# Routing of the first layer: steps at other points of the first batch, a chunk's numbers by one comparison and a scaled copy, the blocks' experts found on 79 partitions

## The chip, the cores and the metric

The kernel runs on one core of a Trainium2 chip. The metric is the device time of one launch in microseconds (us). The core has five engines with queues of their own, each of which works its instructions off in program order: TensorE (PE; its weight loads are PEld), VectorE (DVE), ScalarE (ACT), GpSimd (POOL) and SyncE (SP), which here issues transfers. Semaphores order one against another.

## The reference

Input x is 8 batches of 256 tokens with 256 features. There are two layers, and each adds to x the product of an attention and silu of a feed-forward part, both of the normalised x. The change touches only the routing of layer 0's feed-forward part, a mixture of experts:

```python
t = xf * jax.lax.rsqrt(jnp.mean(xf * xf, axis=-1, keepdims=True) + EPS) * norm_w   # 2048 tokens x 256
logits = t @ gate_w.T + gate_b                                                     # 16 experts
vals, idx = jax.lax.top_k(logits, 4)
gates_k = jax.nn.softmax(vals, axis=-1)
```

Each token goes to its 4 best experts, where two matmuls and an activation are applied, and the four outputs are added with the gates as weights. Attention of layer 0 has 32 query heads and 8 key heads of 8 elements, causal, over 256 tokens.

## The kernel before

Layer 0 walks over the 8 batches; each is an attention. In batches 1 to 7 the experts run beside it, twelve blocks of 128 rows in each of batches 1 to 6 and seven in the last (79 in all): a row of a block is a token that chose the block's expert, fetched by GpSimd with an indirect transfer. In batch 0, where no block is known yet, the routing runs beside the attention. Layer 1 follows, and the change doesn't touch it.

Each engine has its own generator `attention()` and its own `routing()`, and `weave` interleaves them: after tick n of attention the engine issues as many steps of the routing as `ROUTE_AT[n]` says. The order in each queue is thus written out by hand, and an engine that waits in a routing step holds back all attention behind it. Ticks of attention: 0 normalise x (VectorE), 1 turn xn (TensorE) and copy xnT (ScalarE), 2 QKV and rotate of the first half, 3 rotate of the second, 4 to 7 the turning of q (four times), 8 that of k, 9 to 32 the 24 fills of row scores, each with a row maximum on VectorE over a ring of four banks, 33 the turning of the maxima and their sending to the shift rows, 34 to 65 the key scores (24 fills of 3 to a group of heads and one empty tick behind each group; fill f is at tick 34 + 4(f // 3) + f % 3) over two banks, each with an exp on ScalarE. The first context is computed behind fill 13 (tick 51), and the exp of fill 12 waits for it; turned contexts and VectorE's normalising are at ticks 57, 61, 67 and 68, the second context is at tick 66, the output projection at 69.

The routing's steps: weigh 16 tiles of x by norm_w (VectorE, L908) and scale them (ScalarE, L694); store t (SyncE); for each of four pairs of batches turn t (TensorE L446, copied by ScalarE L701) and score (L457); `choose` (VectorE, top four and the mask, L868 to L879); count (TensorE L468 to L473); `place` (VectorE L883 to L900: the row of each token and expert, then the lane and block number of that row); sixteen chunks, one for each 128 tokens; and at the end `block_tokens` (L929) and `name_experts` (L839 to L842), which finds the expert of each block on one partition. A chunk is made by VectorE: `numbers`, which holds the token's number at the block it goes to (four instructions of 79 columns, L921), and `lanes`, a one-hot of its lane (512 columns, L923). TensorE multiplies the two (L481) into one bank. There are four buffers for each, so VectorE makes chunk c only when chunk c - 4 has been used (`onehot_used`). When all sixteen are in, GpSimd gathers the rows of the first two blocks.

With `ROUTE_AT` as it was, VectorE and ScalarE weigh and scale four tiles at tick 0, four at each of the ticks 2 to 4; choose is at tick 8, place at 34, VectorE's chunks at 44, 48, 52 and 56, TensorE's use of them at 48, 52, 56 and 60.

Of the kernel before, what the change touches and what calls it, by code (L numbers as in the profile page):

```python
# [37 lines left out]
def build(nc, a, out):  # L38
# [4 lines left out]
    with ExitStack() as ctx:  # L43
# [28 lines left out]
        m["block_no"] = sb("block_no", [1, BLOCKS])  # L72
# [61 lines left out]
CONSTS = 22  # L134
# [25 lines left out]
def layer0(nc, a, m, t_rows, y_rows, s_rows):  # L160
# [13 lines left out]
    ROUTE_AT = {0: 1, 1: 1, 2: 2, 3: 2, 4: 1, 5: 1, 8: 1, 14: 1, 34: 1, 44: 1, 48: 1, 52: 1, 56: 1, 60: 1}  # L174
    with ExitStack() as ctx:
        def sb(name, shape, dt=F32):
# [10 lines left out]
                           "t_turned", "t_cols", "logit_psum", "mask_bf", "counted", "placed", "places",  # L187
                           "lanes_made", "onehot_used"] + counts)
# [33 lines left out]
        expert_no = sb("expert_no", [1, BLOCKS])  # L222
# [22 lines left out]
        ended = work[0:1, 2:7, :].rearrange("p n i -> p (n i)")[:, 0:BLOCKS * E].rearrange("p (n e) -> p n e", e=E)  # L245
# [12 lines left out]
        places_f = work[:, 5, P:2 * P].rearrange("p (w n k) -> p w n k", w=2, n=NT)  # L258
        lane_of = work[:, 1, 0:NT * TOPK // 2].bitcast(F16).rearrange("p (n k) -> p n k", n=NT)
# [5 lines left out]
        ROUTE_STEPS = 2 * (B // 2) + 3 + CHUNKS // 4 + 1  # L265
# [3 lines left out]
        def _(sp):  # L269
# [3 lines left out]
            for c in range(0, NT // CH, 2):  # L273
# [11 lines left out]
                          (m["block_no"][:], a["block_no"]), (m["token_no"][:], a["token_no"]),  # L285
# [6 lines left out]
            def routing():  # L292
                for pair in range(B // 2):
                    for u in range(2):
                        n = (2 * pair + u) * QT
                        sp.wait_ge(s["t_made"], n + QT)
                        sp.dma_start(t_rows.rearrange("(i p) d -> p i d", p=P)[:, n:n + QT, :],
                                     t[:, n:n + QT, :]).then_inc(stored[u], 16)
# [138 lines left out]
        def _(pe):  # L437
            pe.wait_ge(s["consts_in"], 16 * CONSTS)

            def routing():  # L440
# [19 lines left out]

                for pair in range(B // 2):
# [218 lines left out]
        def _(act):  # L680
# [1129 lines left out]
```

## Time and profile before

| | |
|---|---|
| median of 3 runs | 1166.3 us (1165.63 to 1167.18) |
| profiled execution, its own time | 1169.29 us |
| span of the profile | 1167.5 us |
| TensorE / VectorE / ScalarE / GpSimd busy | 1008.6 / 685.9 / 436.9 / 222.4 us |
| mean granted clock of TensorE | 0.958 |

The median is that of plain runs; the profile is of one execution, and its times count from the start of the span. The first batch lies in the first 130 us. In lists of instructions a line such as "x16" is a run of sixteen merged ones, its second number the time from the start of the first to the end of the last. What stands in brackets is the idle time of the engine before it and what ended it.

### The profile page before, as it was taken

The page shows a single profiled execution, that of the slowest core. Times are in us where ns is not written, and L with a number is a line of the kernel's source. Part 1 is how long each engine was busy: PE and PEld are TensorE (multiplying, and loading weights), DVE is VectorE, ACT ScalarE, POOL GpSimd, SP SyncE. Part 2 cuts the span into 40 slices and gives each one's busy share as a digit, 9 for nine tenths or more (in the row PEclk, how much of TensorE's full clock was granted, in tenths as well). Part 3 has the DMA queues.
Part 4 walks back from the last instruction along what each step waited for, and adds up shares of the span by engine and source line. Part 5 has one row for each costly group of instructions (what it writes and reads, how often), then busy time and mean ns, then how long its engine had stood idle before and what let it go on. Part 6 is the DMA issues. An engine that isn't in the chain of part 4 may idle for free. (4 is left out here: it accounts for less than half of the span.)

```text
span 1167.5 us, 18570 instructions
## 1 busy us (share of the span) xinstructions
PE 1008.6 (86%) x5202; PEld 640.3 (55%) x5203; DVE 685.9 (59%) x1804; ACT 436.9 (37%) x950; POOL 222.4 (19%) x398
## 2 busy tenths in 40 slices
PE   2877799899899899899899897369999999999997
PEld 1634355455455455455465463146667666676665
DVE  4399382582582482483483481557667676676862
ACT  1304135335335335335335334123344433444333
POOL 4001121121121121121121114222222122121000
PEclk9578799999999999999999999779999999999999
DMA  8530011110110110110110114111110111101000
GB/s 308 197 144 5 25 46 36 39 45 31 43 45 29 45 45 28 45 45 28 45 44 29 45 37 141 44 41 34 32 37 23 40 32 31 37 23 40 19 10 10
DMA packets 35503, 59.13 MB, mean 51 GB/s; under 512 B 7058, under 2 KB 29586, under 8 KB 34962
## 3 DMA queue, kind: packets, MB, share of 16 engines
q0 software_dynamic: 7584, 21.96, 6.8%
q1 hardware_dynamic: 26258, 23.18, 6.0%
q10 hardware_dynamic: 1632, 13.63, 3.0%
q8 instruction: 14, 0.23, 0.1%
q14 instruction: 15, 0.12, 0.0%
HBM read 41.26 MB, written 16.91 MB: 50 GB/s over the span
## 5 line engine op out<-in xcount | busy, mean ns | idle before, releaser
L1043 DVE TENSOR_SCALAR expert_work<-bank 128x256 f32<-128x256 f32 x79 | 33.5, 425 | 201.2 <-PE bank L646 198.3
L646 PE MATMUL bank<-large,expert_work 128*128 x316 | 149.0, 594 | 0.0
L748 ACT ACTIVATE shared<-bank 128x512 f32<-128x512 f32 x192 | 111.6, 598 | 80.1 <-PE bank L591 43.7
L1013 DVE TENSOR_REDUCE nmax<-bank 128x2 f32<-128x512 f32 (+1 forms) x192 | 119.2, 683 | 1.6 <-PE bank L537 1.6
L364 POOL COPY rows_no<-block_tokens 128x1 uint32 (+1 forms) x79 | 18.8, 238 | 510.9 <-PE bank L627 425.6
L784 ACT ACTIVATE expert_work<-expert_work 128x256 f32<-128x256 f32 x79 | 33.0, 417 | 193.5 <-DVE expert_work L1043 193.5
L1419 PE MATMUL bank<-xnT,large 128*128 128x256 f32 (+1 forms) x384 | 92.9, 382 | 0.0
L368 POOL DMA_INDIRECT rows_in<-normed_rows,rows_no x79 | 80.8, 1023 | 20.6 <-issue 18.0
L666 PE MATMUL bank<-w,expert_work 128*128 x316 | 83.2, 386 | 0.0
L646 PEld LDWEIGHTS bank<-large,expert_work 128*128 128x128 f32 x316 | 57.5, 190 | 42.4 <-issue 39.3
L540 PE MATMUL bank<-kT,qT 128*128 128x512 f32 x128 | 70.4, 565 | 3.6 <-DVE nmax L1013 2.6
L1419 PEld LDWEIGHTS bank<-xnT,large 128*128 128x128 f32 (+1 forms) x384 | 66.0, 182 | 12.5 <-issue 3.3
L589 PE MATMUL bank<-qT,kT 128*128 128x512 f32 x128 | 63.8, 499 | 9.8 <-DMA shift<-nmaxT 6.1
L1501 ACT ACTIVATE p<-bank 128x512 f32<-128x512 f32 x96 | 54.7, 595 | 35.3 <-PE bank L1369 25.8
L1531 ACT ACTIVATE htanh<-bank,s_gate 128x256 f32<-128x256 f32 (+1 forms) x48 | 22.7, 472 | 107.7 <-PE bank L1419 107.5
L1652 DVE TENSOR_REDUCE nmax<-bank 128x2 f32<-128x512 f32 (+1 forms) x96 | 60.3, 683 | 2.4 <-PE bank L1326 1.6
L1253 POOL DMA_INDIRECT large<-expert_rows,rows_no x56 | 57.1, 1019 | 9.6 <-issue 3.1
L666 PEld LDWEIGHTS bank<-w,expert_work 128*128 128x128 f32 x316 | 54.0, 191 | 5.8
L798 ACT ACTIVATE expert_work<-bank 128x256 f32<-128x256 f32 x79 | 30.3, 384 | 70.9 <-PE bank L666 69.8
L591 PE MATMUL bank<-shift,step 128*128 128x512 f32 x128 | 52.5, 410 | 0.0
L1431 PE MATMUL bank<-large,hid 128*128 128x256 f32 (+1 forms) x192 | 48.9, 383 | 0.0
L1251 POOL TENSOR_TENSOR ready<-ready 128x1 f32<-128x1 f32 x56 | 11.8, 210 | 193.2 <-DVE nmax L1652 51.9
(251 smaller groups left out, 2075.1 us busy)
## 6 DMA issues: line engine op xcount, KB each, us to landing
expert_rows<-expert_work SPq DMA_DIRECT2D x79, 128.0 KB, 1.8
large<-in_w ACTq DMA_DIRECT2D x2, 4096.0 KB, 18.9
w<-in_w ACTq DMA_DIRECT2D x2, 2048.0 KB, 10.1
attention_rows<-s_sb SPq DMA_DIRECT2D x9, 256.0 KB, 2.2
large<-attention_rows SPq DMA_DIRECT2D x9, 256.0 KB, 2.9
normed_rows<-w SPq DMA_DIRECT2D x8, 256.0 KB, 6.3
out_x<-dout SPq DMA_DIRECT2D x8, 256.0 KB, 2.2
shift<-nmaxT SPq DMA_DIRECT2D x96, 6.0 KB
```

Of the source, the lines that this page charges most:

```text
L368: nc.gpsimd.indirect_dma_start(rows_in[:, u, :], None, t_rows, bass.IndirectOffsetOnAxis(rows_no[:, u:u + 1], 0)).then_inc(gathered[u], 16)
L540: pe.matmul(o[:], qT[:, hj, P:T], kT[:, hj // 4, 2 * u - 2:2 * u, :], start=True, stop=False)
L589: pe.matmul(o[:], kT[:, h, g % 4, 0:P], qT[:, 4 * h + 2 * u:4 * h + 2 * u + 2, :], start=True, stop=False)
L591: ins = pe.matmul(o[:], m["step"][:], m["shift"][:, g % 2, 2 * u:2 * u + 2, 0:T], start=False, stop=True)
L646: ins = pe.matmul(HB[:], rowsT[:, c * P:(c + 1) * P], w1[:, c, bass.ds(e * 2 * I, 2 * I)], start=False, stop=(c == KC - 1))
L666: ins = pe.matmul(YB[:, 0:D], actT[:, c * P:(c + 1) * P], w2[:, c, bass.ds(e * D, D)], start=False, stop=(c == KC - 1))
L748: act.activation(dst, S[f % 2][:], ACT.Exp, scale=float(HD0) ** -0.5).then_inc(s["probs"], 1)
L1013: V.tensor_reduce(dst, src, AX.X, ALU.max, negate=True).then_inc(s["row_max"], 1)
L1253: nc.gpsimd.indirect_dma_start(rows[:, c, :], None, y_rows, bass.IndirectOffsetOnAxis(rows_no[:, c:c + 1], 0)).then_inc(s["rows_in1"], 16)
L1419: ins = pe.matmul(HIDDEN[c % 2][0:r, n * T:(n + 1) * T], w[:, k, c * P:c * P + r], xnT[:, k, :], start=(k == 0), stop=(k == KC - 1))
L1501: act.activation(dst.rearrange("p j q -> p (j q)"), S[f_ % 2][:], ACT.Exp, scale=float(HD1) ** -0.5).then_inc(s["probs1"], 1)
L1652: V.tensor_reduce(dst, src, AX.X, ALU.max, negate=True).then_inc(s["row_max1"], 1)
```

## The change

At the start all sixteen tiles are weighed and scaled in two steps (ticks 0 and 1) ahead of the turning and scoring, which TensorE now begins at tick 2, behind QKV: turnings are at the ticks 2, 3, 4 and 8, scorings at 2, 3, 6 and 10. ScalarE copies the turned t at the ticks of the scorings. choose is at tick 20, count (and ScalarE's issue of the load of w2) at 24, place at 33. VectorE's chunks stand at 38, 44, 50 and 62; ScalarE's new copies at the same ticks; TensorE's use of them at 44, 50, 62 and 66; block_tokens at 66.

A chunk's `numbers` is now one comparison of 4 x 79 columns with the block numbers (a broadcast operand) on VectorE, and a copy with the token's number as its scale on ScalarE. TensorE waits for both. The blocks' experts are found by one comparison of 16 columns on 79 partitions and one sum in `place`, a transpose on TensorE at tick 38, and a minimum on VectorE ahead of chunk 8. The constant `block_no` goes.

```diff
-CONSTS = 22
+CONSTS = 21
...
-    ROUTE_AT = {0: 1, 1: 1, 2: 2, 3: 2, 4: 1, 5: 1, 8: 1, 14: 1, 34: 1, 44: 1, 48: 1, 52: 1, 56: 1, 60: 1}
+    ROUTE_AT = {0: 1, 1: 1, 2: 2, 3: 2, 4: 1, 6: 1, 8: 1, 10: 1, 20: 1, 24: 1, 33: 1, 38: 1, 44: 1, 50: 1, 62: 1, 66: 1}
...
-        places_f = work[:, 5, P:2 * P].rearrange("p (w n k) -> p w n k", w=2, n=NT)
-        lane_of = work[:, 1, 0:NT * TOPK // 2].bitcast(F16).rearrange("p (n k) -> p n k", n=NT)
+        place_of = work[:, 5, P:P + P // 2].bitcast(F16).rearrange("p (w n k) -> p w n k", w=2, n=NT)
+        reached = work[0:BLOCKS, 5, P + P // 2:P + P // 2 + E]
+        expert_no = work[0:BLOCKS, 5, P + P // 2 + E:P + P // 2 + E + 1]
...
-        ROUTE_STEPS = 2 * (B // 2) + 3 + CHUNKS // 4 + 1
+        ROUTE_STEPS = 2 + 2 * (B // 2) + 3 + CHUNKS // 4 + 1
...
@@ SyncE, routing() @@
-                for pair in range(B // 2):
-                    for u in range(2):
-                        n = (2 * pair + u) * QT
+                for w in range(2):
+                    for b in range(B // 2 * w, B // 2 * w + B // 2):
+                        n = b * QT
                         sp.wait_ge(s["t_made"], n + QT)
...
@@ TensorE, routing() @@
+                yield
+                yield
                 for pair in range(B // 2):
                     turn(pair)
                     yield
...
                 ins.then_inc(s["counted"], 1)
                 yield
                 yield
+                pe.wait_ge(s["experts_found"], 2)
+                pe.transpose(TB[0:1, 0:BLOCKS], expert_no, m["ident"][0:BLOCKS, 0:BLOCKS]).then_inc(s["experts_turned"], 1)
                 yield
                 for c in range(CHUNKS):
                     pe.wait_ge(s["lanes_made"], c + 1)
+                    pe.wait_ge(s["numbers_made"], c + 1)
...
@@ ScalarE, routing() @@
+                for w in range(2):
+                    for n in range(NT // 2 * w, NT // 2 * w + NT // 2):
+                        act.wait_ge(s["weighted"], n + 1)
+                        act.activation(t[:, n, :], t[:, n, :], ACT.Copy, scale=mr[:, 2, n:n + 1]).then_inc(s["t_made"], 1)
+                    yield
                 for pair in range(B // 2):
-                    for u in range(2):
-                        for i in range(QT):
-                            n = (2 * pair + u) * QT + i
-                            act.wait_ge(s["weighted"], n + 1)
-                            act.activation(t[:, n, :], t[:, n, :], ACT.Copy,
-                                           scale=mr[:, 2, n:n + 1]).then_inc(s["t_made"], 1)
                     yield
...
-                for _ in range(ROUTE_STEPS - 2 * (B // 2)):
-                    yield
+                yield
+                yield
+                for c in range(CHUNKS):
+                    act.wait_ge(s["eq_made"], c + 1)
+                    part = numbers[:, c % 4].rearrange("p k l -> p (k l)")
+                    act.activation(part, part, ACT.Copy, scale=m["token_no"][:, c:c + 1]).then_inc(s["numbers_made"], 1)
+                    if c % 4 == 3:
+                        yield
+                yield
...
@@ VectorE, place() @@
-                dve.tensor_copy(lane_of, places[:, 0]).then_inc(s["placed"], 1)
-                dve.tensor_copy(places_f, places).then_inc(s["placed"], 1)
-                dve.wait_ge(s["placed"], 2)
+                dve.tensor_copy(place_of, places).then_inc(s["placed"], 1)
+                V.tensor_scalar(reached, end[0:BLOCKS, :], m["token_no"][0:BLOCKS, 0:1], None,
+                                ALU.is_le).then_inc(s["experts_found"], 1)
+                dve.wait_ge(s["placed"], 1)
+                dve.wait_ge(s["experts_found"], 1)
+                V.tensor_reduce(expert_no, reached, AX.X, ALU.add).then_inc(s["experts_found"], 1)
...
@@ VectorE, routing() @@
-                for pair in range(B // 2):
-                    for u in range(2):
-                        for i in range(QT):
-                            n = (2 * pair + u) * QT + i
-                            dve.scalar_tensor_tensor(out=t[:, n, :], in0=x[:, n, :], scalar=mr[:, 0, n:n + 1],
-                                                     in1=norm_w, op0=ALU.subtract, op1=ALU.mult).then_inc(s["weighted"], 1)
-                    yield
+                for w in range(2):
+                    for n in range(NT // 2 * w, NT // 2 * w + NT // 2):
+                        dve.scalar_tensor_tensor(out=t[:, n, :], in0=x[:, n, :], scalar=mr[:, 0, n:n + 1], in1=norm_w,
+                                                 op0=ALU.subtract, op1=ALU.mult).then_inc(s["weighted"], 1)
+                    yield
+                for _ in range(2 * (B // 2)):
                     yield
...
                     if ch >= 4:
                         dve.wait_ge(s["onehot_used"], ch - 3)
-                    for k in range(TOPK):
-                        V.tensor_scalar(numbers[:, ch % 4, k, :], m["block_nos"][:], places_f[:, 1, ch, k:k + 1],
-                                        m["token_no"][:, ch:ch + 1], ALU.is_equal, ALU.mult)
+                    if ch == 8:
+                        dve.wait_ge(s["experts_turned"], 1)
+                        V.tensor_scalar(m["block_expert"][:], TB[0:1, 0:BLOCKS], float(E - 1), None,
+                                        ALU.min).then_inc(s["experts_known"], 1)
+                    V.tensor_tensor(numbers[:, ch % 4], m["block_nos"][:].unsqueeze(1).broadcast_to([P, TOPK, BLOCKS]),
+                                    place_of[:, 1, ch, :].unsqueeze(2).broadcast_to([P, TOPK, BLOCKS]),
+                                    ALU.is_equal).then_inc(s["eq_made"], 1)
...
-                name_experts()
                 yield
```

## Rows read from the trace of the kernel before

**Rows 1.** Timeline, row maxima: start us, us, engine, line, operation, out<-in, count [idle before]

```profile
59.32 0.42 DVE L868 TENSOR_TENSOR logits<-bank,s_sb 128x256 f32<-128x256 f32 x1
...
64.53 3.67 DVE L1013 TENSOR_REDUCE nmax<-bank 128x4 f32<-128x512 f32 x6
...
66.91 1.81 PE L470 MATMUL bank<-ctx_sb 128*128 128x240 bf16 x15
...
69.84 10.86 DVE L1013 TENSOR_REDUCE nmax<-bank 128x4 f32<-128x512 f32 x18 [1.64 <-PE bank L537]
```

**Rows 2.** Timeline of TensorE (PE), key scores, contexts and chunks

```profile
83.92 0.76 PE L589 MATMUL bank<-qT,kT 128*128 128x512 f32 x1 [2.77 <-DMA shift<-nmaxT]
...
89.71 0.47 PE L589 MATMUL bank<-qT,kT 128*128 128x512 f32 x1
...
93.98 0.48 PE L481 MATMUL bank<-expert_work,rows_in 128*128 128x79 f16 x8
...
95.69 1.06 PE L557 MATMUL bank<-shared,v 128*32 128x512 f32 x8
...
103.05 0.33 PE L481 MATMUL bank<-expert_work,rows_in 128*128 128x79 f16 x4
...
106.45 0.33 PE L481 MATMUL bank<-expert_work 128*128 128x79 f16 x4 [1.12 <-DVE expert_work L923]
...
112.23 0.33 PE L481 MATMUL bank<-expert_work 128*128 128x79 f16 x4 [1.12 <-DVE expert_work L923]
...
116.67 1.93 PE L557 MATMUL bank<-shared,v 128*32 128x512 f32 x8 [0.69 <-ACT shared L748]
```

**Rows 3.** Windows, 1 us: busy PE, PEld, DVE, ACT, POOL; granted clock; DMA share; GB/s

```profile
35.00:36.00 1.00, 1.00 (x6) 0.70 (x5) 0.98 (x4) 0.81 (x3) 0.00 (x0) 0.54 0.80 336
...
89.00:90.00 1.00, 1.00 (x3) 0.42 (x3) 1.00 (x4) 0.70 (x2) 0.00 (x0) 0.66 0.00 0
...
106.00:107.00 1.00, 0.55 (x7) 0.55 (x8) 1.00 (x5) 0.00 (x0) 0.00 (x0) 0.88 0.00 0
```

**Rows 4.** Timeline of the start, all engines

```profile
17.26 4.53 POOL L381 CAST shift<-w 128x384 fp32r<-128x384 f32 x8
...
18.79 2.63 DVE L908 SCALAR_TENSOR_TENSOR w<-x,mean_rstd,w 128x256 f32<-128x256 f32 x4
...
20.88 1.70 ACT L694 ACTIVATE w<-w,mean_rstd 128x256 f32<-128x256 f32 x4
...
24.76 0.60 ACT L719 ACTIVATE xnT<-bank 128x512 f32<-128x512 f32 x1 [2.17 <-PE bank L495]
...
25.90 1.96 PE L457 MATMUL bank<-w 128*128 128x16 f32 x16 [1.17 <-ACT w L701]
...
27.70 4.52 PE L504 MATMUL bank<-w_qkv,xnT 128*128 128x384 f32 x8
...
38.06 3.26 DVE L908 SCALAR_TENSOR_TENSOR w<-x,mean_rstd,w 128x256 f32<-128x256 f32 x8
```

**Rows 5.** Timeline of TensorE, turning and scoring of pair 1

```profile
34.79 1.92 PE L446 MATMUL bank<-ident,w 128*128 128x128 f32 x8 [2.56 <-ACT w L694]
...
36.49 3.48 PE L457 MATMUL bank<-w 128*128 128x16 f32 x16
```

**Rows 6.** Timeline of VectorE, from place to the naming of the experts

```profile
81.72 0.40 DVE L883 TENSOR_TENSOR ctx_sb<-bank,ctx_sb 128x256 f32<-128x256 f32 x1
...
87.14 0.94 DVE L921 TENSOR_SCALAR expert_work<-block_nos,expert_work,token_no 128x79 f16<-128x79 f16 x4
...
87.99 0.69 DVE L923 TENSOR_TENSOR rows_in<-lane_no,expert_work 128x512 f16<-128x512 f16 x1
...
112.75 1.45 DVE L839 TENSOR_TENSOR expert_work<-last_block,block_no 1x1264 f32<-1x1264 f32 x1
```

**Rows 7.** Timeline, first gather and its first use

```profile
114.69 1.12 POOL L368 DMA_INDIRECT rows_in<-normed_rows,rows_no  x1 [0.16 <-issue]
...
131.05 0.64 PE L627 MATMUL bank<-ident,rows_in 128*128 128x128 f32 x2
```

More of the change, by code:

```diff
@@ L186, in layer0 @@
                            "cleared", "shaped", "scaled", "vec", "weighted", "t_made", "stored_even", "stored_odd",
-                           "t_turned", "t_cols", "logit_psum", "mask_bf", "counted", "placed", "places",
-                           "lanes_made", "onehot_used"] + counts)
+                           "t_turned", "t_cols", "logit_psum", "mask_bf", "counted", "placed",
+                           "lanes_made", "eq_made", "numbers_made", "experts_found", "experts_turned", "onehot_used"] + counts)
         GATES_LATER = 12
@@ L244, in layer0 @@
         scratch = work[:, 1, :].rearrange("p (n e) -> p n e", e=E)
-        ended = work[0:1, 2:7, :].rearrange("p n i -> p (n i)")[:, 0:BLOCKS * E].rearrange("p (n e) -> p n e", e=E)
         spare, taken = ctx_sb[:].rearrange("p i n -> p (i n)"), [0]
@@ L284, in _ @@
                           (upto.rearrange("p e f -> p (e f)"), a["upto"].rearrange("p e f -> p (e f)")),
-                          (m["block_no"][:], a["block_no"]), (m["token_no"][:], a["token_no"]),
+                          (m["token_no"][:], a["token_no"]),
                           (m["lane_no"][:], a["lane_no"]), (m["block_nos"][:], a["block_nos"])]
@@ L292, in routing @@
             def routing():
-                for pair in range(B // 2):
-                    for u in range(2):
-                        n = (2 * pair + u) * QT
+                for w in range(2):
+                    for b in range(B // 2 * w, B // 2 * w + B // 2):
+                        n = b * QT
                         sp.wait_ge(s["t_made"], n + QT)
                         sp.dma_start(t_rows.rearrange("(i p) d -> p i d", p=P)[:, n:n + QT, :],
-                                     t[:, n:n + QT, :]).then_inc(stored[u], 16)
-                    yield
+                                     t[:, n:n + QT, :]).then_inc(stored[b % 2], 16)
                     yield
                 sp.wait_ge(s["shaped"], 1)
-                for _ in range(ROUTE_STEPS - 2 * (B // 2)):
+                for _ in range(ROUTE_STEPS - 2):
                     yield
@@ L709, in routing @@
                     act.dma_start(w2[:, k, :], a["w2"][k * P:(k + 1) * P, :]).then_inc(s["experts_in"], 16)
-                for _ in range(ROUTE_STEPS - 2 * (B // 2)):
-                    yield
+                yield
[7 more added lines that the diff above has]
+                yield
             def batch(b, first, pairs, blocks):
@@ L834, in gates @@
                     c.link(V.tensor_reduce(m["gates"][:, :, k], scratch, AX.X, ALU.add))
-            def name_experts():
-                c = Chain(dve, s["places"])
-                c.link(V.tensor_tensor(ended, end[0:1, :].unsqueeze(1).broadcast_to([1, BLOCKS, E]),
-                                       m["block_no"][:].unsqueeze(2).broadcast_to([1, BLOCKS, E]), ALU.is_le))
-                c.link(V.tensor_reduce(expert_no[:], ended, AX.X, ALU.add))
-                V.tensor_scalar(m["block_expert"][:], expert_no[:], float(E - 1), None, ALU.min).then_inc(s["experts_known"], 1)
             def find_stats():
```

5 lines of the change are left out of this document (1 added, 4 removed).

## The prediction

> **What bounds the kernel now.** I read the page first: its slices show that the first tenth of the span differs from the rest, and the diff touches only that part. Then I read the timeline of each engine up to 135 us, the waits there, and windows of one microsecond for the granted clock. The profiled execution took 1169.3 us, its span 1167.5, against the median of 1166.3; I add the sum to the median, for the 3.0 us between them stay.
>
> The first batch has three parts. Up to 59 us TensorE works through its queue: QKV, and the turning and scoring of four pairs of batches for the routing, mixed with the turning of q and k. From 59.3 to 80.7 VectorE is the bound [rows 1]: choose 5.2 us (59.32 to 64.53), then 24 row maxima, about 0.605 us each from one start to the next (18 in 10.86), with one idle of 1.64 us in which TensorE was counting. From 83.92 (I call this K) to 116.67 TensorE and ScalarE hand each other 24 fills of key scores over two banks, and each fill has one exp. In that stretch TensorE also does the one-hot chunks. There the reader should see that the first four and the next four chunks find their data ready, and that the last eight don't: TensorE stands idle 1.12 us ahead of one chunk after the other until VectorE has made it [rows 2]. Six fills from 83.92 to 89.71 are 0.96 us each, six from 89.71 to 93.98 are 0.71 each. The granted clock explains it: half (1.2 GHz) up to about 89.3, full (2.4 GHz) after, and half again from 106.7, after TensorE had been nearly idle for three microseconds; the same happens at 35.5 after the idle ahead of 34.79 [rows 3].
>
> **The start (ticks 0 to 10).** VectorE now issues all sixteen weighings ahead of rotate. Four of them take 2.63 us while GpSimd casts, eight take 3.26 later, without it [rows 4]: 0.64 against 0.40 us each. The GpSimd work now lies beside all sixteen, so I take 0.64: the eighth ends at 24.0, the sixteenth at 29.1 (25.3 if the slowing ended at once). ScalarE scales eight tiles where it scaled four ahead of the copy of xnT (0.40 us each), but it then only follows VectorE: eighth done at 24.5, xnT done at 25.1, where it was done at 25.4. QKV starts at 25.2 instead of 27.7, because the turning and scoring of pair 0 (21.9 to 27.7) no longer stand ahead of it; they come behind. rotate starts at 29.1 and ends near 35.4, 2.6 us earlier than now, and this is worth nothing by itself, since q's turn is not reached before 40 us.
>
> TensorE's queue from 25.2 is then: QKV 4.5 (as now, across both clocks; 3 to 5.2 are my bounds, by the ratio of a scoring at full, 1.96, and at half clock, 3.48), four turnings of 1.7 = 6.9 and three scorings of 3.4 at half clock = 10.2 [rows 5], one of 2.6 partly at full clock (1.96 in [rows 4]), five turnings of q and k at 0.87, half of a pair's turning, = 4.4, one wait of 1.2 ahead of the third scoring (ScalarE copies q and then two halves of tT), and fills 0 to 2 at 0.8 = 2.4. Sum 32.2: the third maximum can start at 57.5. From there VectorE has 22 maxima, 13.3, choose, 5.2, an idle behind choose while TensorE counts and fills (2.45 us of counting at half clock, of which 1.81 are a row of [rows 1], and 0.9 for the fill, less four maxima that are already waiting, 2.4: 1.0), and 0.5 because a fill at half clock (0.72) is slower than a maximum. That is 77.5, against 80.70. **Stage one gains 3.2.** With QKV at half clock throughout and all scorings slow it gains 1.5; with QKV at full clock 4.7.
>
> **The key part.** All times count from K, which moves with stage one. VectorE has place (from K-2.2 [rows 6]), now with one cast of 0.2 less and the two small ones for the experts more (some 0.15 net): its first comparison starts at K+3.4. A chunk is now one comparison of 316 elements instead of four of 79 (0.94 together), and the unchanged lanes of 512 elements at 0.69. A pass of 512 at 0.69 scales to 0.49 for 316, 0.40 from start to start; with 0.60 for the lanes a chunk is 1.0 instead of 1.45. Bounds: 0.9 (if it ran at twice the rate) and 1.2. Sixteen chunks give VectorE 7.2 us back; the naming of the experts on one partition, 3.1 us from 112.75 [rows 6], goes too, but it hid beside key scores and is worth 0 on the path. The new transpose is about 0.2 on TensorE, behind fill 3.
>
> What is added is sixteen copies on ScalarE: four tiles of 256 take 1.70 [rows 4], so 0.45 each for 316, 1.9 per four. They stand in ScalarE's queue between exps, and each waits for its comparison. I follow the four places:
> - Behind fill 3 (tick 38): its exp ends at about K+4.7 (four fills of 0.96, the exp of 0.6 by the page's costliest groups, the hand-over). The fourth comparison ends at K+6.9, the copy at K+7.5, exp 4 at K+8.1 instead of K+5.7. Fill 6 needs it: it starts at K+8.1 where it was K+5.8. Loss 2.3.
> - Behind fill 8 (tick 44): VectorE may write chunk 4 only when TensorE has used chunk 0, at K+10.4, so the comparison of chunk 7 ends at K+14.0, its copy at K+14.5, exp 9 at K+15.1. Exps 9 and 10 and fill 11 wait behind it: fill 11 at K+15.1 where it was K+9.5. Loss 3.3 more.
> - Behind fill 12 (tick 50): exp 12 waits for the first context anyway (four ticks of matmuls from 95.69), so the comparisons are hidden; only the copies stand in the way: 1.1 to 1.9.
> - In exchange chunks 8 to 15 no longer stall TensorE: 103.05 to 106.78 and 110.14 to 112.56, together 6.1, become 1.2. With it fill 18 is at K+26.9 (was K+23.3).
> - Behind fill 21 (tick 62) chunks 8 to 11 are used and the copies 12 to 15 wait for the comparisons behind them: the last ends 3.7 after that use, exps 22 and 23 after it, so the second context starts at K+35.2 where it was K+32.75 [rows 2].
> So with the clock as before in between **2.5 us are lost**. To this comes the clock: the idle at K+11.9 to 15.1 is 3.2 us, longer than those behind which it fell, so three fills at 0.25 more and a part of the first context (eight of its matmuls are 1.06 at full and 1.93 at half clock [rows 2]) are slow: 1.6. Against this the last six fills, at half clock now, may be at full: 0 to 1.5, I take 0.4, as ScalarE's waits break TensorE up there as well. **Loss 3.7**, range 1 to 6.
>
> Chunks 12 to 15 now come behind the second context, beside ScalarE's copy of it, a wait of 1.22 that hides 0.6 to 0.9. block_tokens and the first gather follow at about K+41; the gather's issue (1.12) and its landing put the rows at K+45, and TensorE wants them at K+50, as it now does 14.4 us behind the start of that context [rows 7]. So it is hidden with some 5 us to spare; each microsecond beyond would be on the path. w2 is still loaded when the last scoring is done, at 58; SyncE stores normed rows earlier, beside w1's load, both long before their use; the one constant less ends the constants 0.4 earlier, while VectorE's own chain to 17.7 sets the start.
>
> Sum: -3.2 + 3.7 = +0.5.
>
> A rule speaks to the comparison's price. The row shows 512 fp16 elements with a broadcast second operand at 0.69 [rows 6]. The Trainium skill, "VectorE: DVE Perf Modes", section "The perf-mode tier table (the rule you actually need)", gives a two-tensor operation in SBUF on 16-bit data twice the rate of fp32. This would make the comparison 0.33 and the chunk 0.85, each block of ScalarE 0.5 shorter, and the sum about -1. The row stands at one element a cycle, so the trace speaks against it here.
>
> One way of the start speaks against the change. Beside GpSimd's casts (eight in 4.53 us, 0.57 each) VectorE's weighings go at 0.64 instead of 0.40, slowed but not stopped [rows 4]. If both took turns, a weighing would take 0.97 and the eighth, and QKV with it, come 2.6 later: stage one would gain 0.6. The Trainium skill, "SBUF — State Buffer", section "Who interferes with whom", has this as its rule: an operation with two SBUF inputs and a GpSimd instruction that reads there exclude each other for the whole instruction. The four weighings measured don't bear it out; I give it one chance in ten, inside the slower rival.
>
> **Rivals.**
> 1. *ScalarE's queue becomes the bound (slower).* The mechanism is the one priced above: copies that wait for comparisons that wait for TensorE. It decides when its loss exceeds stage one's gain by 2.3. For it: the order of the queue is fixed and two of four blocks have no cover. With the lower gain of 1.5, or with weighings and casts in turns (0.6), and the clock low through the first context (loss 5 to 6) the sum is +4: 1170.3. Against it: in the stretch around the first context ScalarE has been idle for 4 us.
> 2. *The freed VectorE counts (faster).* Loss only 1, since comparisons come earlier (0.85 a chunk) and the clock stays full from K+5 to the second context (six fills give 1.5 back); stage one gives 4.7: 1162.6. For it: 6.1 us of chunks' time with stalls shown by name in the waits. Against: the two uncovered blocks.
> 3. *The change does not do what it says*, the sixteen copies cost more than the 48 comparisons saved because a copy from fp16 with a scale by partition runs at 0.6: +0.6 more per block; it goes with rival 1.
>
> **How the numbers follow.** Forecast: no change that can be told. About 0.2%, 2.3 us, is what a measurement of this kernel can tell. Likeliest +0.5, so 1166.8 us, own range 1164.0 to 1168.6; chance 0.43. Rival 1 with rival 3 has 0.33, reaching to 1171; rival 2 has 0.24, reaching to 1162. The range that should hold 8 in 10 is 1162.3 to 1170.6.
>
> **What would show it.** Right: QKV starting near 25; third row maximum near 57.5, maxima ending near 77.5; K near 80.7; a wait of ScalarE for the comparison ahead of exps 4, 9 and 22, two to three microseconds each, none ahead of 13; no wait of TensorE for lanes; second context at K+35 to K+38. Wrong: QKV not earlier, or K not at least 1.5 earlier (stage one); or the second context at K+33 or less (the blocks are covered), which would make it faster than I say; a wait of TensorE for the gather in batch 1 would make it slower than all of this.

## The result, and the profile after

The kernel after takes 1161.52 us (median of 20 runs, 1157.3 to 1164.54) against 1166.77 of the kernel before in the same rounds: a ratio of 0.9952, 95% interval 0.994 to 0.9965. It is faster, by more than the 0.2% that can be told, and lies below the range of the forecast (1166.8, 1162.3 to 1170.6). The profiled execution took 1163.06 us, its span 1161.3.

The stages between points of the two traces, in us. K is the first key fill; the store of batch n ends its attention.

| stretch | before | after | change |
|---|---|---|---|
| start of the span to QKV of batch 0 | 27.70 | 26.92 | -0.8 |
| QKV to the first row fill | 31.64 | 21.75 | -9.9 |
| first row fill to K | 24.58 | 27.16 | +2.6 |
| K to the second context | 32.75 | 38.93 | +6.2 |
| second context to the store of batch 0 | 13.45 | 12.40 | -1.0 |
| batch 1 (store to store) | 91.33 | 89.28 | -2.1 |
| batches 2 to 7 and the store that closes layer 0 | 527.49 | 527.30 | -0.2 |
| layer 1, to the last store | 415.99 | 414.98 | -1.0 |

Two stages moved by much more than forecast, in opposite directions (-8.1 for -3.2 up to K, +6.2 for +3.7 behind it), and batch 1, which the sum did not hold at all, became 2.1 shorter. Both columns are of one execution each: they differ by 6.2 in all, the medians by 5.25.

TensorE's timeline of the kernel after, to the row fills: start, time from first to last, engine and line, operation, and in brackets the idle time ahead and what ended it.

```profile
19.05 1.09 PE L497 MATMUL bank<-ident,xn 128*128 128x128 f32 x4 [19.05 <-DVE xn L993]
26.92 4.64 PE L506 MATMUL bank<-w_qkv,xnT 128*128 128x384 f32 x8 [6.79 <-ACT xnT L728]
31.40 1.04 PE L443 MATMUL bank<-ident,w 128*128 128x128 f32 x8
32.68 1.96 PE L454 MATMUL bank<-w 128*128 128x16 f32 x16 [0.25 <-ACT w L702]
...
35.81 2.17 PE L454 MATMUL bank<-w 128*128 128x16 f32 x16 [0.25 <-ACT w L702]
...
42.88 2.40 PE L454 MATMUL bank<-w 128*128 128x16 f32 x16 [1.23 <-ACT w L702]
...
50.38 2.19 PE L454 MATMUL bank<-w 128*128 128x16 f32 x16
```

Behind QKV nothing waits longer than 1.23 us, and the four scorings take 2.0 to 2.4 where three of those of before took 3.5 [rows 5]. The last scoring now stands among the row fills, and VectorE's row maxima show what this takes back:

```profile
49.95 1.36 DVE L1019 TENSOR_REDUCE nmax<-bank 128x4 f32<-128x512 f32 x2 [1.34 <-PE bank L539]
53.05 6.07 DVE L1019 TENSOR_REDUCE nmax<-bank 128x2 f32<-128x512 f32 x10 [1.74 <-PE bank L543]
...
67.70 4.90 DVE L1019 TENSOR_REDUCE nmax<-bank 128x2 f32<-128x512 f32 x8 [0.99 <-PE bank L543]
```

From the start of the first fill VectorE is idle for 1.3 us (48.67 to 49.95; in before `choose` lay there), for 1.74 during the scoring and for 0.99 behind `choose`: 4.0 in all, against 1.64 [rows 1]. That is 2.4 of the 2.6 us by which this stretch grew.

VectorE's weighings and what GpSimd does beside them, from their timelines:

```profile
18.86 12.09 DVE L910 SCALAR_TENSOR_TENSOR w<-x,mean_rstd,w 128x256 f32<-128x256 f32 x16
17.33 4.54 POOL L378 CAST shift<-w 128x384 fp32r<-128x384 f32 x8
21.82 1.01 POOL L381 CAST bias<-w 128x768 bf16<-128x768 f32 x1
22.91 1.69 POOL L383 TENSOR_TENSOR w<-w,bias 128x768 f32<-128x768 f32 x1
26.61 1.69 POOL L389 TENSOR_TENSOR bias<-w 32x768 bf16<-32x768 f32 x1
```

Sixteen weighings took 12.09, 0.76 each; the forecast had 0.64.

The key part of after, ScalarE first, then TensorE:

```profile
82.75 0.56 ACT L717 ACTIVATE expert_work<-expert_work,token_no 128x316 f16<-128x316 f16 x1 [0.44 <-DVE expert_work L927]
83.21 1.06 ACT L757 ACTIVATE shared<-bank 128x512 f32<-128x512 f32 x2
90.39 0.56 ACT L717 ACTIVATE expert_work<-expert_work,token_no 128x316 f16<-128x316 f16 x1 [0.44 <-DVE expert_work L927]
98.74 1.89 ACT L717 ACTIVATE expert_work<-expert_work,token_no 128x316 f16<-128x316 f16 x4
113.18 0.56 ACT L717 ACTIVATE expert_work<-expert_work,token_no 128x316 f16<-128x316 f16 x1 [0.44 <-DVE expert_work L927]
```

```profile
75.83 0.77 PE L591 MATMUL bank<-qT,kT 128*128 128x512 f32 x1 [2.77 <-DMA shift<-nmaxT]
83.94 0.47 PE L591 MATMUL bank<-qT,kT 128*128 128x512 f32 x1 [2.17 <-ACT shared L757]
91.49 0.50 PE L596 MATMUL bank<-qT,kT 128*128 128x512 f32 x1 [2.34 <-ACT shared L757]
95.28 1.11 PE L559 MATMUL bank<-shared,v 128*32 128x512 f32 x8
104.84 0.77 PE L591 MATMUL bank<-qT,kT 128*128 128x512 f32 x1
114.76 1.06 PE L559 MATMUL bank<-shared,v 128*32 128x512 f32 x8 [3.68 <-ACT shared L757]
119.42 0.47 PE L483 MATMUL bank<-expert_work 128*128 128x79 f16 x8
```

Where [rows 2] has TensorE waiting for VectorE ahead of chunks, here it waits for exps that stand behind scaled copies: 2.17 ahead of fill 6, 2.34 ahead of fill 11, 3.68 ahead of the second context. The copies themselves are short (four in 1.89); in three of the four groups ScalarE also waits some 0.4 ahead of most copies for the next comparison.

### The profile page after: what moved, and what is told of

Its sections match the earlier page's. It is cut to its first block and busy times, and to the rows that moved or that the text cites. A ratio compares the mean times of both kernels' runs of the same rounds, so it can differ in the third digit from the quotient of the medians.

```text
span 1161.3 us, 18555 instructions
## 1 busy us (share of the span) xinstructions
PE 1000.4 (86%) x5203; PEld 636.2 (55%) x5204; DVE 681.1 (59%) x1755; ACT 444.9 (38%) x966; POOL 221.3 (19%) x398
## 6 DMA issues: line engine op xcount, KB each, us to landing
normed_rows<-w SPq DMA_DIRECT2D x8, 256.0 KB, 15.7
```

## Experiments

All are timed beside the kernel before on the same chip, and the ratio is to it.

**e1_start.** The kernel before with the start of after alone (weighings and scalings in two steps, turnings and scorings at their new ticks).

```diff
-    ROUTE_AT = {0: 1, 1: 1, 2: 2, 3: 2, 4: 1, 5: 1, 8: 1, 14: 1, 34: 1, 44: 1, 48: 1, 52: 1, 56: 1, 60: 1}
+    ROUTE_AT = {0: 1, 1: 1, 2: 2, 3: 2, 4: 1, 6: 1, 8: 1, 10: 1, 20: 1, 24: 1, 33: 1, 44: 1, 48: 1, 52: 1, 56: 1, 60: 1}
```

> The kernel before with the new start alone: weighings and scalings at ticks 0 and 1, turning and scoring behind QKV, choose at 20, count at 24, place at 33; chunks, their numbers and the naming of experts as before, at ticks 44 to 60. Theory (the gain is the start: key scores began 8.1 us earlier, at 75.83 instead of 83.92, and the new chunk part gives back 6.2 of it): key scores start near 76, the second context starts 32.8 us behind them as before (36 if the clock falls elsewhere), the time is 1166.8 - 8 = 1159, with the clock's luck 1157 to 1162. Rival (the gain comes from the chunks and VectorE's saved time, the start is covered): 1165 to 1168, and the second context starts where it did, near 116.

1157.79 us, ratio 0.9918 (0.9894 to 0.9941). K at 75.81, as in after, and K to the second context 32.6, as in before. By the medians the start alone (-8.6) is worth more than the whole change (-5.3), though the two intervals just touch; batch 1 stays at 91.28.

**e2_chunks.** The kernel after with the start of before (`place` stays at tick 33).

> The kernel before with the new chunk part alone (one comparison and ScalarE's copy, experts on 79 partitions, ticks 38 to 66), the start as before. Theory: key scores start where they did (82 to 84), the second context 38.9 us behind them instead of 32.75, so 1166.8 + 6 = 1172.8, or 1169 to 1174 if the clock takes another course; waits of ScalarE for the comparison ahead of exps 4, 9, 22. Rival (the chunk part is what gains): 1160 to 1164.

1169.87 us, ratio 1.0031 (1.0014 to 1.0048): the chunk part alone makes the kernel slower. K to the second context is 36.6 (+3.8); batch 1 takes 89.45. The two parts add up: -8.6 and +3.5 by the medians, -5.3 together.

**e3_no_copies.** The kernel after without ScalarE's scaled copies, so the numbers stay ones and are not multiplied by the tokens' numbers; the rows that are gathered are others, as many. TensorE waits for the comparisons in place of the copies.

```diff
-                    part = numbers[:, c % 4].rearrange("p k l -> p (k l)")
-                    act.activation(part, part, ACT.Copy, scale=m["token_no"][:, c:c + 1]).then_inc(s["numbers_made"], 1)
```

> The changed kernel without ScalarE's sixteen copies: the numbers are left unscaled by the token's number, so the rows gathered are others. Theory (ScalarE's queue is what costs in the key part): fill 6 at 5.9 us behind the first, not 8.1, fill 11 near 9.5 to 10.5, second context 29 to 32 us behind the first fill instead of 38.9, time 1161.5 - 7 to 9 = 1153 to 1155. Rival (the key part is long because of the clock and TensorE's own chunks): less than 2 us, 1160 or more.

1147.36 us, ratio 0.9834 (0.9808 to 0.9859), 14 us below after and 6 below what was expected. K to the second context is 25.5, 13.4 less, for 7.2 us of copies (16 at 0.45). So nearly half of what they cost is not their work: it is waiting, and a lower clock (granted 0.79 from 84 to 92 in after, 1.00 from 83 to 91 here).

**e4_pool_copies.** The copies on GpSimd instead of ScalarE.

```diff
-                    act.activation(part, part, ACT.Copy, scale=m["token_no"][:, c:c + 1]).then_inc(s["numbers_made"], 1)
+                nc.gpsimd.tensor_scalar(part, part, m["token_no"][:, c:c + 1], None, ALU.mult).then_inc(s["numbers_made"], 1)
```

> The changed kernel with the sixteen scaled copies on GpSimd instead of ScalarE; GpSimd has nothing else to do then. Theory: as without copies (second context 29 to 33 us behind the first fill) if a copy of 316 fp16 on GpSimd takes under 1.0 us, 1153 to 1157. Rival: VectorE's comparisons and GpSimd's copies slow each other, as the weighings at the start did (0.76 instead of 0.40 from start to start), or a copy takes over 1.5 us, and TensorE waits for the numbers at ticks 50, 62: 1158 to 1163.

1154.78 us, ratio 0.9898 (0.9876 to 0.992). Off ScalarE the copies cost less although each takes longer, and the second context comes at K+31.5. A copy takes 1.06 us on GpSimd where VectorE is idle. Two of the sixteen, at 79.7 and 93.4, began while VectorE made four chunks one behind the other, and took 4.37 and 4.45: each ended 0.9 behind VectorE's last, and VectorE's instructions kept their 0.47 and 0.68. So the rival had a part in it: beside these chunks it is GpSimd that waits.

```profile
79.72 12.99 POOL L395 TENSOR_SCALAR expert_work<-expert_work,token_no 128x316 f16<-128x316 f16 x8 [50.61 <-DVE expert_work L929]
93.38 7.60 POOL L395 TENSOR_SCALAR expert_work<-expert_work,token_no 128x316 f16<-128x316 f16 x4 [0.68 <-DVE expert_work L929]
```

**e5_late_copies.** The kernel after with a list of its own for each engine: ScalarE's copies come four or five ticks behind VectorE's comparisons, in place of the same tick. The third and fourth step of VectorE and TensorE move a little too (50 to 52 and 62 to 61), so the gain is that of the three lists together.

```diff
+    AT_PE  = {..., 38: 1, 44: 1, 52: 1, 61: 1, 66: 1}
+    AT_ACT = {..., 42: 1, 48: 1, 57: 1, 65: 1, 66: 1}
+    AT_DVE = {..., 38: 1, 44: 1, 52: 1, 61: 1, 66: 1}
```

> The changed kernel with the same work, only the chunk steps at other ticks, one list for each engine: ScalarE's copies behind fills 6, 11, 17 and 23 (ticks 42, 48, 57, 65) when their comparisons are already made, TensorE's use of chunks at 44, 52, 61, 66, VectorE's comparisons at 38, 44, 52, 61. Theory (the copies cost through their waits, hardly by their own 1.9 us per four): second context 28 to 31 us behind the first fill instead of 38.9, time 1149 to 1154. Rival (the copies' own time on ScalarE is the cost): 33 us or more, 1157 to 1161.

1148.62 us, ratio 0.9845 (0.9818 to 0.9871): with all sixteen copies its median is within 1.3 us of the kernel that has none. The second context stands at K+26.95. Two windows of each trace (length; busy time and instructions of TensorE, its loads, VectorE, ScalarE, GpSimd; granted clock) show the clock's side of the gain, first after, then e5_late_copies:

```profile
84.00:92.00 8.00, 5.44 (x28) 3.51 (x28) 4.09 (x8) 5.17 (x10) 0.00 (x0) 0.79 0.01 3
102.00:109.00 7.00, 6.35 (x19) 4.48 (x18) 0.71 (x3) 3.94 (x8) 0.00 (x0) 0.52 0.00 1
```

```profile
84.00:92.00 8.00, 6.69 (x40) 2.66 (x40) 3.13 (x7) 5.37 (x11) 0.00 (x0) 1.00 0.01 2
102.00:109.00 7.00, 4.78 (x48) 2.16 (x48) 3.04 (x9) 3.33 (x7) 1.88 (x5) 1.00 0.01 2
```

From 102 to 109 the granted clock is all but at half in after (0.52; half is 1.2 GHz), at full in the other. The counts of matmuls can't be set against each other, since e5_late_copies is already at its second context there.

**e8_key_filled.** The kernel after with five matmuls of 512 bf16 columns, whose result nobody reads, behind each of the fills 5 and 10, so in TensorE's two waits.

> The changed kernel with five matmuls of 512 bf16 columns that nothing reads behind fill 5 and five behind fill 10, where TensorE waited 2.2 and 2.3 us for ScalarE. Theory (part of the key part's loss beyond the waits is the clock, which falls behind these idles): the clock is full from about 82 to the first context, second context 37 to 38 us behind the first fill instead of 38.9, time 1159 to 1161. Rival (the clock in the key part costs nothing, ScalarE is late in any case): 38.9 and 1161 to 1162.

1158.31 us, ratio 0.9926 (0.9897 to 0.9955). The queue and the copies are those of after; the clock stays at full from 77 to 107, and the second context is at K+34.5 in place of K+38.9. Between these two executions some 4 us of the key part's 38.9 are thus the clock's. The profiled execution of this kernel lies 4.2 us below its median, that of after 1.5 above, and the medians differ by 3.2. The interval overlaps that of after (0.994 to 0.9965), so as a time the gain is likely and not shown.

**e6_filled.** The kernel before with eight such matmuls in the idle of 2.56 us ahead of turning pair 1.

> The kernel before with eight matmuls of 512 bf16 columns that nothing reads, on TensorE between the scoring of pair 0 with QKV and the turning of pair 1, where it stood idle from 32.2 to 34.8. Theory (stage one gained because no idle lay behind QKV and the clock stayed full, so turning and scoring went at about 1.1 and 2.0 us instead of 1.9 and 3.5): the clock stays full past 36, scoring of pair 1 takes 2.0, key scores start 2 to 5 us earlier than 83.92, time 1162 to 1165. Rival (turning and scoring themselves bring the clock down, or the gain was the order): scoring 3.4 or more, key scores at 84 to 85, time 1167 to 1168.

1166.93 us, ratio 1.0005 (0.9985 to 1.0025). Scoring 1 took 2.38 in place of 3.48, but the tiles weren't ready any sooner:

```profile
29.43 4.54 PE L508 MATMUL bank<-w_qkv,xnT 128*128 128x384 f32 x8
...
37.02 1.45 PE L450 MATMUL bank<-ident,w 128*128 128x128 f32 x8 [1.32 <-ACT w L698]
38.37 2.38 PE L461 MATMUL bank<-w 128*128 128x16 f32 x16
41.77 0.47 PE L450 MATMUL bank<-ident,w 128*128 128x128 f32 x1 [1.03 <-ACT w L698]
```

QKV to K took 56.3 as in before (56.2), and the expected gain of 2 to 5 us was missed. In pair 1 a faster clock alone only turned into a wait for ScalarE. Elsewhere nothing was tried: the clock fell to half at 39.7, with TensorE busy, and scorings 2 and 3 took 3.60 each. What a full clock throughout would give with the late weighings is not shown.

**e9_weigh_early.** e1_start with TensorE's turnings and scorings back at the ticks of before; only the weighings stay early, and ScalarE takes the second eight scalings behind the columns of pair 0.

> e1_start with TensorE's turnings and scorings back at the kernel before's ticks and in its order (turning 0 ahead of batch 0's QKV, scoring 0 just ahead of it, the rest behind it); VectorE still weighs all sixteen tiles at the first two ticks, ScalarE scales eight ahead of batch 0's transposed rows and eight behind the columns of pair 0. What is asked: which half of the new start gives its 8 us, the early weighings or the new places of TensorE's steps. Theory, waits and clock together: what matters is that TensorE finds its tiles ready behind QKV. Then the 2.56 us wait at 32.2 is gone, the engine comes into the scorings busy, and they take about 2.2 us and not 3.5: row fills begin at 50 to 53 us (48.65 in e1_start, 59.34 before), time 1158 to 1162. Rival, places: the scorings stay at 3.5 us each as in the rows of before because they stand among the turnings of the queries, and only the waits go: row fills begin at 54 to 56, time 1162 to 1165. Third: no gain at all without the new places (row fills at 59, 1166 to 1167).

1162.13 us, ratio 0.9944 (0.9922 to 0.9967), just outside the theory's window. By the medians that is 4.6 of the 8.6 us of e1_start. In TensorE's timeline scoring 0 ahead of QKV is slow and delays it; the three behind QKV take 1.96 each:

```profile
28.16 3.28 PE L459 MATMUL bank<-w 128*128 128x16 f32 x16 [2.93 <-ACT w L704]
...
37.25 1.96 PE L459 MATMUL bank<-w 128*128 128x16 f32 x16 [0.25 <-ACT w L704]
...
40.37 1.96 PE L459 MATMUL bank<-w 128*128 128x16 f32 x16 [0.25 <-ACT w L704]
```

QKV to the first row fill takes 21.7, as in after, and it was 31.6 in before. So the early weighings make the stretch behind QKV short, and the new places of TensorE's steps only keep pair 0 from standing ahead of QKV (31.27 here, 26.9 in e1_start).

**e7_last_later.** e1_start with the last chunks used, and the blocks' tokens taken, at tick 66 in place of 60.

```diff
-44: 1, 48: 1, 52: 1, 56: 1, 60: 1}
+44: 1, 48: 1, 52: 1, 56: 1, 66: 1}
```

> The kernel before with the new start and the old chunks (run e1), only the last four chunks are used at tick 66, behind the second context, instead of 60, and block_tokens follows there. Theory (a step behind the second context keeps TensorE from standing idle ahead of the turning, and batch 1 then starts at full clock, as in every run with the new chunk part): the output projection and batch 1's QKV at full clock, batch 1 lasts 89.4 instead of 91.3 from store to store, and the stall of some 2 us ahead of chunks 12 to 15 goes: 1157.8 - 2 to 4.5 = 1153.3 to 1155.8. Rival (batch 1 was shorter by chance or by the naming's absence): batch 1 at 91.3, 1155.5 to 1157.

1157.22 us, ratio 0.993 (0.9905 to 0.9956): not better than e1_start, and the expectation was missed. Batch 1 takes 89.8, as expected, but the old naming of the experts (3.1 us of VectorE) now stands ahead of a normalisation:

```profile
114.93 0.63 PE L575 MATMUL bank<-ident,ctx_sb 128*128 128x128 f32 x4 [2.85 <-DVE cx L978]
```

**e10_naming_later.** e7_last_later with the experts named as in after (79 partitions, one matmul, limited at chunk 8).

> e7_last_later (start as after, chunks as before at ticks 44, 48, 52, 56, tokens of the blocks taken at tick 66) with the experts of the blocks named as in the kernel after: on 79 partitions behind place(), turned by one matmul, limited at chunk 8. e7_last_later's trace has the old naming, 3.1 us of VectorE from 111.13 to 114.2, ahead of the normalising of the second context, and TensorE waits 2.85 us for that. Theory: the new naming is worth nothing where the kernel before had it and 2 to 3 us at tick 66: this kernel 1154 to 1155.5, batch 1 in about 89.5 us, second context at K+32.5 and the wait for normalise under 0.5 us. Rival: the wait only moves to another engine or the new naming costs at tick 33 (its 79-partition comparison and reduction delay the first chunk's scorings): 1156.5 to 1158.

1155.4 us, ratio 0.9898 (0.9881 to 0.9914), 0.3% below e7_last_later, and the wait at that place is the common one:

```profile
116.69 0.63 PE L578 MATMUL bank<-ident,ctx_sb 128*128 128x128 f32 x4 [0.77 <-DVE cx L980]
```

At the tick where after has the last chunks the new naming takes away 2.1 us of that wait (the medians differ by 1.8, and the two intervals overlap). That it is worth nothing where before had it, beside the key scores, is argued and not tried.

**e12_pool_later.** The kernel after; GpSimd waits for the sixteenth weighing before it prepares the bias.

```diff
+            pool.wait_ge(s["weighted"], NT)
             nc.gpsimd.tensor_copy(bias[:], b12).then_inc(s["parts"], 1)
```

> The kernel after; GpSimd waits for the sixteenth weighing before it begins its five preparing operations of the bias (0.9 to 1.7 us each, 21.8 to 28.3 in after). There a weighing took 0.72 us beside the casts, 1.04 beside the next operations and 1.86 beside each of the two subtractions, 0.47 behind them. Theory: a weighing (two inputs in SBUF) ends only when the GpSimd instruction beside it ends, so the bias work alone holds back ScalarE's scalings and QKV. Without it the weighings go at 0.64 until 21.8 and at 0.40 after: the eighth ends at 23.4 (25.8 in after), the sixteenth at 26.6 (30.95), QKV starts at 24.4 to 25 (26.9 in after, 25.2 predicted), the first key fill 1.5 to 2.5 us earlier than QKV+48.9 of after would be from 26.9, and the time is 1159 to 1160.5. Rival: the weighings after 22 are slow for another cause (the transfers of these microseconds, about 500 GB/s at that time): they stay at about 0.9 and the time at 1161 to 1162.

1159.84 us, ratio 0.9935 (0.9916 to 0.9953). VectorE, TensorE and GpSimd:

```profile
18.80 7.63 DVE L911 SCALAR_TENSOR_TENSOR w<-x,mean_rstd,w 128x256 f32<-128x256 f32 x16
24.72 4.68 PE L507 MATMUL bank<-w_qkv,xnT 128*128 128x384 f32 x8 [4.66 <-ACT xnT L729]
31.15 1.75 DVE L972 TENSOR_TENSOR shared<-shared 128x128 fp32r<-128x128 f32 x1
31.11 1.64 POOL L390 TENSOR_TENSOR bias<-w 32x768 bf16<-32x768 f32 x1
```

The sixteen weighings take 7.63 in place of 12.09, and QKV starts 2.2 us earlier. The bias work has only moved: a step of the rotation now takes 1.75 beside the 1.64 of GpSimd, though the same step of the second rotation, with GpSimd idle, takes 0.29, and TensorE waits 1.02 us for it. The key part begins at 75.9 as in after in this execution, where the third scoring is at half clock again (3.59); the intervals of the two kernels overlap a little, so the gain as a time (1.7) is likely and not shown.

**e11_copy_first and e13_both.** e11 is e5_late_copies with ScalarE's copy of batch 0's turned rows ahead of its scalings, and the second eight tiles weighed behind the rotations; e13 is e11 with GpSimd's wait of e12.

> e5_late_copies with ScalarE's copy of the turned rows of batch 0 ahead of its eight scalings, and the second eight tiles weighed behind the second rotation (VectorE) and scaled behind the key columns (ScalarE); pairs 2 and 3 are turned and scored among the row fills. Theory: batch 0's QKV waits for ScalarE's queue alone (it starts at 26.9 in after, the rows are turned by 20.2), so it starts at 21 to 22; the row fills begin 2 to 5 us earlier (at 44 to 47), the maxima end as much earlier if choosing the experts, which needs all scores, does not take its place. Then 1144 to 1147. Rival: the second half of the weighings, 6 us of VectorE behind the rotations, makes kT's columns and the maxima late and the scores with them; the choosing ends later than now and TensorE waits longer for the counted choices (4.5 us now): 1148 to 1153.

> e11_copy_first with the same wait of GpSimd. QKV starts at 22 as in e11 (ScalarE's copy goes first), but the eighth weighing ends at 23.4 instead of 25.8, so the first rotation begins at 24.5 instead of about 26, and the second half of the weighings stands beside GpSimd's bias work only if it reaches them (GpSimd waits for the sixteenth, so it doesn't). Theory: 1 to 2 us earlier throughout stage one: 1144 to 1145. Rival: the stage is bound by the choosing of the experts (behind the last scoring at 51.9, among the maxima), which waits for TensorE's queue and not for VectorE: 1145.5 to 1146.5.

1145.83 us (0.9817, 0.9798 to 0.9836) and 1143.95 us (0.9808, 0.9786 to 0.9829). QKV starts at 22.0 and the first row fill at 38.7, ten microseconds earlier than in after; the key part begins only at 73.3, 2.6 earlier. VectorE's timeline of e11 says who took the place:

```profile
46.27 0.69 DVE L1027 TENSOR_REDUCE nmax<-bank 128x2 f32<-128x512 f32 x1 [4.25 <-PE bank L546]
...
49.53 1.36 DVE L1027 TENSOR_REDUCE nmax<-bank 128x2 f32<-128x512 f32 x2 [1.68 <-PE bank L546]
52.48 3.68 DVE L1027 TENSOR_REDUCE nmax<-bank 128x4 f32<-128x512 f32 x6 [1.59 <-PE bank L542]
```

The turnings and scorings of pairs 2 and 3 now lie among the row fills, and the row maxima wait for them. The wait of 4.25 us is a scoring of 2.90 in TensorE's queue and, ahead of it, 1.20 in which TensorE waits for ScalarE. The two are the fastest kernels here that compute everything, 20.9 and 22.5 us below before by the medians; e13 is not told from e11.

## Why the prediction was wrong, by its steps

The forecast was a draw of two large terms, -3.2 and +3.7. Its map of the queues held at nearly every place; both sizes missed, and one term was absent.

**The start.** Forecast 3.2, measured 8.1.
- *QKV at 25.2*: 26.92. The weighing's price was wrong. 0.64 is the pace beside GpSimd's short casts, all that [rows 4] shows; in after a weighing that overlapped one of the longer bias operations took 1.04, and one beside a subtraction 1.86. [rows 4] held no weighing beside them, since the four of before had ended when they began. e12 shows the cause: without them, 0.48 on average. The other kernels with this start agree: the later GpSimd's bias work begins behind the first weighing, the sooner QKV follows (4.2 us and QKV 6.6 behind the first weighing in e4, 3.0 and 8.1 in after, 1.7 and 9.5 in e10).
- *The rule that was given one chance in ten.* Beside short casts the row holds (0.64, not 0.97); beside GpSimd's long instructions a weighing lasts as long as the instruction, 1.86 for 1.69. The eighth weighing was forecast at 24.0, by the rule at 26.6, and was done at 25.8, since its scaling starts at 25.87. The Trainium skill, "SBUF — State Buffer", section "Who interferes with whom", says that a VectorE instruction with two SBUF inputs contends with a GpSimd one that reads SBUF, and that the lock is exclusive. By that rule the trace agrees for the long instructions, here with VectorE held and in e4 with GpSimd held, and one in ten was too little.
- *Three scorings of 3.4 and one of 2.6*: this is the main miss. From start to start they took 1.81, 2.01, 2.24 and 2.03, together 8.1 for 12.8. The forecast took the half clock behind 34.79, which [rows 3] show, as a property of the scorings, and it did not stay with them in the new order. Turnings (6.1 with 0.5 of waits, for 6.9), q's and k's (3.9 for 4.4), QKV (4.5), the wait (1.2) and the fills (2.35 for 2.4) came near. Sum from QKV to the third maximum 26.1 for 32.2. From there to the end of the maxima it was 19.6 for 20.0.
- It is no luck of one execution: the eight kernels with this start took 46.4 (e8) to 50.7 (e4) from QKV to K, the three with the start of before 56.2 to 56.7, and the forecast had 55.5.
- What is shown of the cause: early weighings shorten the stretch behind QKV (e9), and a full clock in pair 1 without them doesn't (e6). What is not: the clock's own course. In after it falls at 37.4 where TensorE has been all but steadily busy since 26.92, and is back at full from 40.8, before the idle of 41.6 to 42.9 (windows of the trace, columns as above):

```profile
37.00:38.00 1.00, 1.00 (x8) 1.00 (x9) 0.17 (x1) 0.00 (x0) 0.00 (x0) 0.70 1.73 541
39.00:40.00 1.00, 1.00 (x7) 1.00 (x6) 0.00 (x0) 0.55 (x1) 0.00 (x0) 0.50 0.68 235
40.00:41.00 1.00, 1.00 (x7) 1.00 (x7) 0.00 (x0) 0.00 (x0) 0.00 (x0) 0.59 1.05 368
42.00:43.00 1.00, 0.12 (x1) 0.12 (x2) 0.00 (x0) 1.00 (x3) 0.00 (x0) 1.00 1.09 380
45.00:46.00 1.00, 1.00 (x6) 1.00 (x6) 0.00 (x0) 0.00 (x0) 0.00 (x0) 0.50 0.05 16
```

That speaks against "idle ahead of it made it slow", as the forecast read [rows 3]. In e12 the third scoring is slow, in e9 the one ahead of QKV (3.28) and none behind it. What decides these microseconds stays open.

**The key part.** Forecast 3.7 (1 to 6), measured 6.2.
- Right to a few tenths: the first comparison at K+3.4 (79.24), a chunk 1.0 (1.00), four copies 1.9 (1.89), fill 6 at K+8.1 (8.11), nothing lost at tick 50 but the copies, no wait for lanes, the rows of the gather in time. Fill 11 was forecast at K+15.1 and came at K+15.7, fill 18 at K+26.9 and 29.0, the second context at K+36.4 with the clock's 1.2 and 38.9.
- The failed term is the clock: 1.2 net, and from fill 11 on the trace has the half clock from 92 to 95.8 and from 102.6 to 109, where the forecast had given back 0.4. Against e8 the clock's part is 4.4. The same key part took 38.4 in e12 and 36.6 in e2, so its size changes with the execution: e2's +3.8 would have looked like a hit.
- The comparison: 0.48 for 316 elements and 0.40 to the next start, as scaled from [rows 6]; the twice higher rate of the rule cited beside it did not show, with a broadcast second operand here as in that row.

**Behind it.** The forecast gave batch 1 nothing. In before the clock is at half in the projection and QKV of batch 1 (0.50 from 124 to 134), in after mostly full (0.89): QKV there takes 2.84 for 3.84. QKV of batch 1 in TensorE's timelines of before, after and e6_filled:

```profile
132.02 3.84 PE L504 MATMUL bank<-w_qkv,xnT 128*128 128x384 f32 x8 [0.34 <-ACT xnT L719]
```

```profile
128.61 2.84 PE L506 MATMUL bank<-w_qkv,xnT 128*128 128x384 f32 x8 [0.55 <-ACT xnT L728]
```

```profile
130.92 2.84 PE L508 MATMUL bank<-w_qkv,xnT 128*128 128x384 f32 x8 [0.55 <-ACT xnT L723]
```

The eleven kernels that use the last chunks at tick 66, behind the second context, have batch 1 in 89.3 to 89.8. Of the four at tick 60 before, e1_start and e9_weigh_early have 91.3 to 91.4, but e6_filled has 89.78. So what goes with the shorter batch is the full clock in this QKV, and the tick alone does not decide it. With the 1.0 between the second context and the store it is -3.1, a term that the forecast did not have. The place at tick 66 goes with it in all eleven, but e6_filled has it without that place, so its cause stays open. Of layer 1's -1.0 nothing is claimed: no instruction of it is changed.

**The rivals.** Rival 1's mechanism was there (ScalarE's queue the bound, loss 6), and lost against a stage one that gained 8.1. Rival 2's time (1162.6) is near, but its reason (a loss of only 1) is wrong. Rival 3 is refuted: a copy costs 0.45 from start to start, and with better places (e5) all sixteen cost 1.3 us by the medians.

## What to carry to other kernels

Where a change frees one engine's work by giving it to another, put the new step where its input is already there: by the medians the same sixteen copies cost 14 us directly behind their comparisons, the clock's part included, and about 1 us four or five ticks later. A clock level read at an instruction in the trace of before is not a price of that instruction: carry both levels as bounds through the whole sum, and ask what else in the schedule becomes ready. And a slow-down measured beside one kind of neighbour holds for that neighbour only: look at what the other engine does in the microseconds that the moved work will cover.

## What was not expected of the hardware

- A VectorE operation with two SBUF inputs lasts as long as the long GpSimd operation beside it: 1.86 for 1.69 (after) against 0.47 alone, 1.75 for 1.64 (e12) against 0.29; GpSimd's own took 1.69 for 1.64 and 1.01 for 0.82. Casts with one input were held too in e12 (0.84 beside GpSimd's 0.90, 0.22 alone).
- It also goes the other way: in e4 a GpSimd copy of 1.06 us took 4.45 beside VectorE's row of comparisons and lanes, which kept their pace.
- In the start the granted clock that the windows report does not match durations: eight turnings take 1.94 at 21.9 in before and 1.04 at 31.4 in after, both under "1.00".
- GpSimd takes 1.06 us for the copy that ScalarE does in 0.56.
